# Issuing the score products of two attention steps together at every odd step

**Profile.** How to read it: one execution, slowest core, us unless ns; L and a number is a source line. 1 busy time by engine, 2 the same in 40 slices (tenths; PEclk the granted TensorE clock), 3 DMA queues, 4 the chain that set the end, 5 groups by cost and what they waited for, 6 DMA issues and landing times. The chain is left out here.

```text
span 2259.0 us, 30237 instructions; the slowest of 8 cores (2250.9 to 2259.0 us)
## 1 busy us (share of the span) xinstructions
PE 2088.8 (92%) x9956; PEld 827.6 (37%) x9956; DVE 1046.5 (46%) x1589; ACT 1109.7 (49%) x1246; POOL 108.3 (5%) x183
## 2 busy tenths in 40 slices
PE   5999999999999878988999999998888899999994
PEld 2323223222223323333444444443333344444442
DVE  5323323434355787676225322127668323525436
ACT  3688888999996636663122011105666212113211
POOL 1000000000000000000010011000000000001111
PEclk9999999999999989999999999999999999999997
DMA  9000000010032520001453466340001245447844
GB/s 214 10 10 1 10 11 4 26 47 20 1 131 54 165 72 1 1 14 25 75 96 56 78 112 113 51 93 11 1 1 29 47 75 86 88 80 118 113 76 75
DMA packets 46020, 129.44 MB, mean 57 GB/s; under 512 B 11936, under 2 KB 12192, under 8 KB 44720
## 3 DMA queue, kind: packets, MB, share of 16 engines
q0 software_dynamic: 29248, 90.52, 24.3%
q1 hardware_dynamic: 16624, 36.99, 4.8%
HBM read 193.29 MB, written 17.30 MB: 93 GB/s over the span
## 5 line engine op out<-in xcount | busy, mean ns | idle before, releaser
L855 ACT ACTIVATE arena<-psD,negb 128x1024 bf16<-128x1024 f32 x512 | 553.2, 1116 | 54.6 <-PE psD L745 52.1
L1970 PE MATMUL psF<-arena 128*128 128x512 bf16 x1408 | 332.3, 379 | 3.7 <-PEq L137 2.7
L2104 ACT ACTIVATE arena<-psF,s_b1i 128x512 bf16<-128x512 f32 x168 | 115.4, 687 | 426.8 <-PE psF L1974 425.8
L2224 DVE SCALAR_TENSOR_TENSOR arena<-psF,s_b1i,arena 128x512 bf16<-128x512 f32 (+1 forms) x176 | 132.1, 750 | 409.3 <-ACT arena L2104 403.6
L1974 PE MATMUL psF<-arena 128*128 128x512 bf16 x1344 | 317.5, 379 | 0.0
L1993 PE MATMUL psF<-arena 128*128 128x512 bf16 x1408 | 305.5, 379 | 2.1 <-DVE arena L2224 2.1
L761 PE MATMUL psD<-arena 128*128 128x512 bf16 x1022 | 305.8, 386 | 1.5 <-DVE arena L865 1.0
L745 PE MATMUL psD<-x_res 64*128 64x512 bf16 x1024 | 200.6, 388 | 10.7 <-ACT arena L855 7.0
L1970 PEld LDWEIGHTS psF<-arena 128*128 128x128 bf16 x1408 | 137.3, 98 | 171.3 <-issue 7.8
L1993 PEld LDWEIGHTS psF<-arena 128*128 128x128 bf16 x1408 | 137.5, 98 | 169.0 <-issue 3.8
L1974 PEld LDWEIGHTS psF<-arena 128*128 128x128 bf16 x1344 | 131.5, 98 | 158.6
(11 more groups left out here) (255 smaller groups left out, 2018.1 us busy)
## 6 DMA issues: line engine op xcount, KB each, us to landing
arena<-w1t POOLq DMA_DIRECT2D x84, 512.0 KB, 5.2
arena<-w2t POOLq DMA_DIRECT2D x32, 704.0 KB, 6.8
yT<-x_res SPq DMA_DIRECT2D x8, 1024.0 KB, 4.4
yT<-x_res POOLq DMA_DIRECT2D x28, 256.0 KB, 7.9
arena<-xq SPq DMA_DIRECT2D x3, 2048.0 KB, 16.2
arena<-wkvh POOLq DMA_DIRECT2D x12, 512.0 KB, 7.7
x_res<-xq SPq DMA_DIRECT2D x5, 1024.0 KB, 9.2
x_res<-wqk POOLq DMA_DIRECT2D x8, 512.0 KB, 5.1
```

Of the source, the lines that this page charges most:

```text
L855: sc.activation(pt[:, sl:sl + 2, :], pb[:, 2 * (gi % 2):2 * (gi % 2) + 2, :], AF.Exp, bias=negb[:, gi // 16:gi // 16 + 1], scale=0.125).th ...
L1970: mm = pe.matmul(pb[:, sg, :], w1b[jp][:, ci, 0:128], xh[:, sg, ci, :], start=(ci == 0), stop=(ci == 7))
L2104: sc.activation(gel[:, sg, :], pb[:, 2 + sg, :], AF.Gelu, bias=b.s_b1i[:, l, 2 * j + 1:2 * j + 2]).then_inc(S("gelu").h, S("gelu").tick((l ...
L2224: ve.scalar_tensor_tensor(G[0:n, j, o:o + QB], pb[0:n, sg, :], b.s_b1i[0:n, l, 2 * j:2 * j + 1], gel[0:n, sg, :], ALU.add, ALU.mult).then_inc(
```

**Old kernel.**

| what | value |
|---|---|
| median of 3 runs | 2260.77 us (2260.67 to 2261.4) |
| profiled execution, its own time | 2260.55 us |
| its span on the slowest core | 2259.0 us |
| TensorE matmul busy | 2088.8 us, 92% |
| ScalarE busy | 1109.7 us, 49% |
| VectorE busy | 1046.5 us, 46% |
| exponentials of the first attention (L855), 512 | 553.2 us busy, 54.6 us idle before them |
| score products (L745), 1024 | 200.6 us busy, 10.7 us idle before them |

**Computes.**

```python
qkv = jnp.einsum('bsd,ed->bse', x, qkv_w) + qkv_b        # x: 2048 x 1024 per core
scores = jnp.einsum('bhqe,bhke->bhqk', q, k) * scale
attn = jax.nn.softmax(scores, axis=-1)
out = jnp.einsum('bhqk,bhke->bhqe', attn, v)
...
# then projection, layer norm, and two layers of local attention and a gated feed-forward net
```

**Modification.** At the start the score products of steps 0 and 1 are issued. From then on an even step issues none, and an odd step gi issues those of gi+1 and gi+2 one behind the other. The value and filling products of both steps follow. Banks, waits and the other engines' programs are as they were.

```diff
     def tensor(pe):
         s_tensor(pe, 0)
+        s_tensor(pe, 1)
         for gi in range(NB * 16):
             p, s = divmod(gi, 64)
             blk, kt = divmod(gi, 16)
-            if gi < LAST:
+            if gi % 2 and gi < LAST:
                 s_tensor(pe, gi + 1)
+                s_tensor(pe, gi + 2)
             if kt == 2:
                 for job, k in FILL[p][s]:
                     job_tensor(pe, job, k)
```

**Estimate beforehand.** TensorE was taken to bound the first attention; with the change, a loop through ScalarE of 4.97 us per four steps adds 11.6 us and the last pair 1.5, together 13 to 17: 2275 us, 8 times in 10 between 2260 and 2290.

**After the run.** About level: a run takes 0.35% more time than it did.

The changed kernel is slower by 0.35%: the ratio to the kernel before is 1.0035, with a 95% interval of 1.0019 to 1.0052. That is about 2268.7 us against 2260.8. Four executions had a median of 2284.59 us, but in two of them the cores of one die ran at a lower clock; the two others took 2266.60 and 2268.94 us.

The account below looks back on a forecast made before the run.

Parts of the forecast that it names:

- The saving: First attention, TensorE: one entry and one exit of the 64-row score products fewer in every two steps, 0.21 us.
- Where it goes: First attention: TensorE's saving becomes idle time ahead of the second score product, which must wait for an exponential.
- The size of the loop: First seven head pairs: four steps take 4.97 us, 1.24 each, 0.026 above today's 1.22; over 448 steps 11.6 us more.
- Uneven filling: First attention: uneven filling adds a little to the time; no size of its own given.
- One mean over seven pairs: First seven head pairs, taken together: 1.24 us a step with the change against 1.22 before.
- The last pair: Last head pair, with almost no filling: the same sum gives 1.064 us against 1.04, 1.5 us more.
- The rest of the kernel: What follows the first attention: unchanged.
- The way to a faster kernel: Loop through ScalarE closes sooner, TensorE keeps 0.11 us a step over most of 448: about 2218 us; chance of faster 0.15.

**Why the prediction was right on the direction and too high on the size.**

The kernel became 0.35% slower, about 2268.7 us, where 2275 was forecast, 8 times in 10 between 2260 and 2290; the loss was 7.9 us instead of 14. The main cause: in each double issue, the score products of two steps one behind the other, the second writes banks that ScalarE's exponential of the step before still reads, and two steps of value and filling products stand behind it in TensorE's queue. TensorE's wait for exponentials before its score products rose from 7.0 to 38.3 us, and ScalarE's idle time before the exponentials from 54.6 to 75.3. With exponentials of 768 instead of 1024 columns in both kernels the sign turns: the first attention, from its first to its last score product, takes 574.6 us with the double issue and 602.5 without, while with the full ones it takes 619.1 and 611.0.

- The saving. The forecast was 0.21 us for every two steps, from an entry and an exit of the 64-row products. Measured, a second score pair comes 0.226 us behind the first and spares 0.19 us, 48.5 us over this stage. Right, a little too large.

- Where it goes. The forecast was that it becomes idle time ahead of the second score product. Right: summed over the stage these products came 66 us later than if each had followed the first by 0.226 us. With the change in the first four of the eight head pairs alone these took 79.5 to 79.9 us (79.7 to 80.6 before) and the others what they took before, and the ratio was 1.0009 (0.9985 to 1.0034).

- The size of the loop. The forecast took the time of four steps as one round: an exponential, the start of the score product that waits for it, two steps of TensorE's work, the start of the exponential that this releases, and the spacing to the next. The sum was 4.97 us for four steps over the first seven head pairs, 1.242 a step, against 1.216 before: 11.6 us more. Measured on core 1 these pairs take 550.0 us, 1.228 a step, against 543.7, 1.214 a step, so 6.3 us more (about 7.5 if the first pair before had had the clock of 0.98 that it was granted after). This is the step that missed, and two of its terms were too long. A gated score product starts 0.14 us after the end of the exponential, not 0.26 (at 640 us of the kernel before the ends of seven exponentials had been placed by an even spacing; the third ends at 642.59 and not 642.47, and the score product starts at 642.73). And exponentials that wait for nothing follow each other every 1.00 to 1.01 us, not 1.035: among those seven one came 1.18 us behind the one before it, as ScalarE had waited there. Together that is 0.14 to 0.16 us too much per four steps.

- What hid most of that miss. With the right terms the sum is 4.82 us, below the 4.86 of the kernel before, and would have called for a slightly faster kernel. Uneven filling, of which the forecast said only that it "adds a little", makes up for it: in the second to fourth head pairs the mean time from the second score to the next first one is 2.07 us, so the loop sums to 1.11 + 0.14 + 2.07 + 0.55 + 1.01 = 4.88, and four steps take 4.97. There 19 to 21 of 32 double issues wait for their banks and the others find them free. An estimate from the trace bears it out: the same terms stepped through with the recorded times from second to next first score (1.51 to 2.6 us) give 4.97, with their mean in place of each 4.89. In the fifth to seventh pairs they give 4.75 to 4.78 against 4.69 to 4.73, and 4.79 to 4.85 were measured, so some 0.05 us there stays open. No run tested an even filling. As two terms too long stood in for a term left out, it is partly luck that the size came out this near.

- One mean over seven pairs. It hid that the first four stand level (79.5 to 79.8 us against 79.7 to 80.6, the 80.6 at a lower clock) and the next three lose 2.0 to 2.8 us each. With less filling the kernel before speeds up to 74.7 us a pair, but the loop's exponentials and waits do not shrink with it: with the mean of 1.91 us from second to next first score in these three pairs the loop sums to 4.72 us, against 4.67 for four steps before, while in the second to fourth it is 4.88 against 4.98.

- The last pair. The forecast was 1.5 us more; it took 68.0 us, against 64.8 on the cores that were granted the full clock there before, so 3.2 more. The 1.7 more on core 1 (66.3 before) comes near the forecast only because its clock was 0.97 there before and 1.00 after.

- The rest of the kernel was forecast to stay as it was; it took about 1.6 us less in the mean of the eight cores, within the spread from core to core. The first attention itself lost 8.1 us on core 1 and 10.9 in the mean of all cores, where 13 to 17 were forecast.

- The way to a faster kernel, a loop that closes sooner, at about 2218 us: not met by this kernel, but with exponentials 0.21 us shorter the loop closed soon enough in the first pairs (spans of 2215.0 to 2221.1 us over the whole kernel, 2222.61 us; with the same exponentials and no double issue six cores had 2243.7 to 2248.1).

**What to carry to other kernels.**

Issuing two like products together saved a change between 128-row and 64-row products, here 0.19 us each time. But with two buffers the second must wait for a consumer that has barely started, and all that stands behind it in the in-order queue waits too. Before merging, add up the loop: consumer's length, wake-up, all the work now queued behind the gated product, and the way back. Compare it with the engine's own work for as many steps, stage by stage rather than on average. What can be done is to put ready work ahead of the gated product (with the value products there the wait fell from 38.3 to 10.7 us, but the two score products no longer stood together and nothing was gained), to shorten the consumer, or to hold a third buffer. The last wasn't tried: this kernel uses all 8 PSUM banks, 4 for scores, 2 for the value products and 2 for filling. The Trainium skill's page "TensorEngine Tiling (Array Packing)", section "Gotcha 1: PSUM Pressure", says that different row tiles write to different PSUM banks. The two products of a score pair do so in this kernel, which takes two banks a step; no run here tried one.

**What the runs showed of the hardware that was not expected.**

- The exponentials overlap a little: one of 128x1024 lasts 1.11 us, but where the scores of the next are ready they start every 1.00 to 1.01 us, before and after the change, and those of 128x768, 0.90 us long, every 0.80.
- A product with 128 rows but only 16 output columns costs as much as a change to 64 rows: behind a 128x128 product it starts after 0.309 us instead of 0.215, and the next 128x128 product is as late again (0.311).
